# Two transformer layers on one core: dense units staged earlier and split over slots, causal scores in three banks

### Which function is being tuned?

```python
# x: (4, 512, 512) float32; 32 heads of 16; B = 4 sequences of T = 512 tokens
x = x + attention(layernorm(x)) @ ow + ob          # L0_attn: softmax over all keys, biases on q, k, v
x = x + layernorm(x) @ dequantized(q_vals, q_scales).T + bias             # L0_ffn
x = x + causal_attention(rotary(q), rotary(k), v) @ wo.T                  # L1_attn, on layernorm(x)
h = relu(s0 * (layernorm(x) @ sign(k0))) * 2       # L1_ffn: three 512x512 matrices of +1 and -1
h = relu(s1 * (scaled(h) @ sign(k1))) * 2          # scaled: the last fifth of the inputs times -4
x = x + s2 * (scaled(h) @ sign(k2))
```

### Which lines change?

- `STAGES` gives each stage a new first slot, and a sixth value, how many passes of 512 columns it may take per slot (0: one unit per slot, as before). Where it is not 0, a unit may be cut into chunks over slots, or several units may share one, and units are put as early as `first_slot` lets their inputs be there.
- For each sequence, the layer-1 stage for q, k and v (`PRE1`, `MIXED1`) directly follows the layer-0 stage after attention, and takes x from the tile on chip instead of loading it from DRAM.
- From slot 123 on, `s_banks[:, 3]` is a second dense bank. Causal score pair 0 lies in bank 2 alone (its two tiles have at most 256 columns each), pair 1 in banks 0 and 1; the order of the query tiles is turned for it, and TensorE's order of instructions in a causal slot changes.
- Unit H: ScalarE makes the relu (VectorE did), and in the last stage VectorE makes the low part (GpSimd did). Some other work moves by a slot or to another engine.

```diff
 STAGES = (
-    (START0, 0, 0, 0, FIRST), (PRE0, 0, 1, 0, 0),
-    (PRE0, 0, 2, 0, 32), (POST0, 0, 0, 1, 48),
-    (PRE0, 0, 3, 0, 64), (POST0, 0, 1, 1, 80),
-    (PRE1, 1, 0, 0, 100), (POST0, 0, 2, 1, 119),
-    (PRE1, 1, 1, 0, 134), (POST0, 0, 3, 1, 153),
-    (PRE1, 1, 2, 0, 168), (PRE1, 1, 3, 0, 186),
-    (POST1, 1, 0, 1, 205), (POST1, 1, 1, 1, 226), (POST1, 1, 2, 1, 247),
-    (POST1, 1, 3, 1, STEPS + 12),
+    (START0, 0, 0, 0, FIRST, 0), (PRE0, 0, 1, 0, 0, 0), (PRE0, 0, 2, 0, 16, 0), (LAST0, 0, 3, 0, 32, 0),
+    (POST0, 0, 0, 1, 48, 0), (PRE1, 1, 0, 0, 60, 0),
+    (POST0, 0, 1, 1, 77, 0), (PRE1, 1, 1, 0, 89, 0),
+    (POST0, 0, 2, 1, 106, 0), (PRE1, 1, 2, 0, 118, 7),
+    (POST0, 0, 3, 1, 138, 7), (MIXED1, 1, 3, 0, 138, 7),
+    (POST1, 1, 0, 1, 170, 7), (POST1, 1, 1, 1, 202, 6.5), (POST1, 1, 2, 1, 234, 5),
+    (POST1, 1, 3, 1, STEPS + 10, 0),
 )
...
+MORE_BANK = 4
+PASSES = {kind: 12 for kind in "QKVOF"} | {"H": 8, "Y": 8, "T": 2}
...
+                both = (0, MORE_BANK) if s > CAUSAL else (0,)
+                while True:
+                    free = [k for k in both if k not in on_bank or units[on_bank[k]].end < s]
+                    if free and (not share or left >= 1):
+                        break
...
+            while done < KT:
+                take = KT - done
+                if share and kind != "T" and s < STEPS:
+                    take = min(take, max(int((left + 1) // size), 0))
+                if take:
+                    chunks[s].append((len(units), done, done + take))
...
-        dense_bank = [d_bank, st_bank[0], st_bank[1], o_bank]
+        dense_bank = [d_bank, st_bank[0], st_bank[1], o_bank, s_banks[:, 3, :]]
...
+        def scores(layer, i):
+
+            if layer and i == 0:
+                return s_banks[:, 2, :].rearrange("p (u t) -> p u t", u=2)
+            at = 0 if layer else 2 * i
+            return s_banks[:, at:at + 2, :]
...
 def x_ahead(u):
 
-    post = STAGES[u.stage][3]
-    if u.kind == "T" and not post:
+    if u.kind == "T" and u.layer == 0 and not STAGES[u.stage][3]:
         return 5
...
                 def slot(s):
-                    j, now = s + LEAD, AT.get(s)
-                    if 0 <= s < STEPS:
+                    j = s + LEAD
+                    if CAUSAL <= s and j < STEPS:
+
                         shifted_tile(s, 0)
-                    if 0 <= j < STEPS:
-                        score_pair(j, 0)
-                    if 0 <= s < STEPS:
+                        score_pair(j, 0, (1,))
                         shifted_tile(s, 1)
+                        score_pair(j, 0, (0,))
...
-                    if now:
-                        dense(now)
+                    for idx, begin, end in CHUNKS[s]:
+                        dense(UNITS[idx], begin, end)
```

More of the change, by code:

```diff
@@ L88 @@
 FIRST = -18
-Unit = namedtuple("Unit", "kind layer b n slot idx bank prior stage")
+CAUSAL = STEPS // 2 - LEAD
+Unit = namedtuple("Unit", "kind layer b n slot end idx bank prior stage")
 PRE0 = [("T", 0), ("T", 1), ("T", 2), ("T", 3), ("Q", 0), ("K", 0), ("V", 0), ("Q", 1), ("K", 1), ("V", 1),
@@ L128, with first_slot @@
-UNITS = list_units()
-AT = {u.slot: u for u in UNITS}
+MORE_BANK = 4
+PASSES = {kind: 12 for kind in "QKVOF"} | {"H": 8, "Y": 8, "T": 2}
+def first_slot(ends, stage, kind, n):
+    at = lambda kind, n, stage=stage: ends.get((stage, kind, n), -99)
+    _, layer, b, _, first, _ = STAGES[stage]
+    gb = layer * B + b
+    if kind == "T":
+        return max(at("O", n) + 3, at("T", n - 1) + 1, at("F", n, stage - 1) + 4 if layer else -99)
+    if kind == "O":
+        behind = max(at(k, n, stage - 1) for k in "VFY") + 2
+        turned = at("K", 3, stage - 1) + (6 if first >= CAUSAL else 5) if STAGES[stage - 1][1] else -99
+        return max(behind, turned, BATCH * (gb + 1) + (10 if first >= CAUSAL else 9))
+    if kind == "V":
+        return max(at("T", n) + 1, BATCH * (gb - 2))
+    return at("T", n if kind == "F" else QT - 1) + 1 if kind in "QKFH" else -99
@@ new lines, in list_units @@
+def list_units():
+    units, chunks, on_bank, ends, turn, s, left = [], defaultdict(list), {}, {}, 0, 0, 0
+    for stage, (plan, layer, b, _, first, share) in enumerate(STAGES):
+        s, left = (max(s, first), share) if share else (first, 0)
+        for kind, n in plan:
+            start = max(s, first_slot(ends, stage, kind, n))
+            assert share or start == s or s >= STEPS, (stage, kind, n, start, s)
+            if start > s:
+                s, left = start, share
+            if 0 <= s < STEPS:
+                both = (0, MORE_BANK) if s > CAUSAL else (0,)
[3 more added lines that the diff above has]
+                        break
+                    s, left = s + 1, share + min(left, 2)
+                    both = (0, MORE_BANK) if s > CAUSAL else (0,)
+                bank = min(free, key=lambda k: on_bank.get(k, -1))
+            else:
+                bank, turn = turn % SIDE_BANKS, turn + 1
+            start, done, size = s, 0, PASSES[kind] // KT
+            while done < KT:
[4 more added lines that the diff above has]
+                    chunks[s].append((len(units), done, done + take))
+                done, left = done + take, left - take * (size if kind != "T" else 0.5)
+                if done < KT:
+                    s, left = s + 1, share + min(left, 2)
+            units.append(Unit(kind, layer, b, n, start, s, len(units), bank, on_bank.get(bank, -1), stage))
+            on_bank[bank] = len(units) - 1
+            ends[stage, kind, n] = s
+            if not share or s >= STEPS:
+                s, left = s + 1, share
+    return units, chunks
@@ L130 @@
+UNITS, CHUNKS = list_units()
+END = UNITS[-1].end + 1
+START_AT, DONE_AT = defaultdict(list), defaultdict(list)
+for _u in UNITS:
+    START_AT[_u.slot].append(_u)
+    DONE_AT[_u.end].append(_u)
 FIND = {(u.stage, u.kind, u.n): u.idx for u in UNITS}
@@ L136 @@
 W0_AT = {FIRST + 2: 0, FIRST + 4: 1, FIRST + 6: 2}
-ROWS_AT = {FIRST + 6: 0, FIRST + 8: 1, -2: 2}
-PLACE = {(layer, b, post): i for i, (_, layer, b, post, _) in enumerate(STAGES)}
+ROWS_AT = {FIRST + 6: 0, FIRST + 8: 1, -1: 2}
+PLACE = {(layer, b, post): i for i, (_, layer, b, post, _, _) in enumerate(STAGES)}
 def order_of(kind, idx):
@@ L181, in root_ahead, with hurried, pieces_until, freed @@
     return 2 if by_vector(u) and not STAGES[u.stage][3] else 1
+def hurried(u):
+    return u.stage == len(STAGES) - 1
 def stats_ahead(u):
     return 2 if STAGES[u.stage][3] else 3
-def pieces_until(name):
-    return max(i for i, p in enumerate(PIECES) if p[0] == name) + 1
+def pieces_until(name, n=None):
+    return max(i for i, p in enumerate(PIECES) if p[0] == name and n in (None, p[1])) + 1
+def freed(idx):
+    return sum(u.kind != "H" for u in UNITS[:idx + 1])
 def raw_slots(i):
@@ L302, in tile_free, with wait_freed, max_bank @@
         def tile_free(eng, stage, n):
[L304 to L308, removed]
+            wait(eng, x_out[n], stores_until(stage))
+            if stage and not STAGES[stage - 1][3]:
+                wait_normed(eng, UNITS[FIND[stage - 1, "T", n]])
+        def wait_freed(eng, idx):
+            if UNITS[idx].kind == "H":
+                eng.wait_ge(hid_full, order_of("H", idx) + 1)
+            else:
+                eng.wait_ge(bank_free, freed(idx))
+        def scores(layer, i):
[3 more added lines that the diff above has]
+            return s_banks[:, at:at + 2, :]
+        def max_bank(v):
+            return 2 if QT * v - 2 + LEAD >= STEPS // 2 else 0
         def pairs_until(stage):
@@ L490, in slot @@
                         spread_sums(SUMS_AT[s])
[L491 to L494, removed]
+                    for u in DONE_AT[s - 1]:
+                        if u.kind in "QK" and u.layer == 0:
+                            store_parts(u)
+                    for u in DONE_AT[s - 3]:
+                        if u.kind in "QK" and u.layer == 1:
+                            store_parts(u)
                     if s in ROWS_AT:
                         load_rows(ROWS_AT[s])
-                    if done and done.kind in ("F", "Y"):
-                        store_x(done)
+                    for u in DONE_AT[s - 1]:
+                        if u.kind in "FY":
+                            store_x(u)
                     if s in RECS_OUT_AT:
@@ L630, in slot @@
-                    for u in (AT.get(s + 2), soon):
-                        if u and u.kind == "T" and u.slot - s == root_ahead(u):
-                            reciprocal_root(u)
[L633 to L638, removed]
+                    for u in DONE_AT[s - 1]:
+                        if u.kind == "H" and not hurried(u):
+                            low_of_hidden(u)
@@ new lines, in slot @@
+                    for u in START_AT[s + 2] + START_AT[s + 1]:
+                        if u.kind == "T" and u.slot - s == root_ahead(u):
+                            reciprocal_root(u)
+                    for u in START_AT[s + 1]:
```

(115 more changed lines are left out.)

156 lines of the change are left out of this document (86 added, 70 removed).

### Where does the old version spend its time?

How to read it: one execution, slowest core, us unless ns; L and a number is a source line. 1 busy time by engine, 2 the same in 40 slices (tenths; PEclk the granted TensorE clock), 3 DMA queues, 4 the chain that set the end, 5 groups by cost and what they waited for, 6 DMA issues and landing times.

```text
span 1342.4 us, 19818 instructions
## 1 busy us (share of the span) xinstructions
PE 1216.0 (91%) x6720; PEld 671.4 (50%) x6720; DVE 905.8 (67%) x1328; ACT 649.9 (48%) x1357; POOL 532.1 (40%) x778
## 2 busy tenths in 40 slices
PE   6799889999999999989999898998998898999867
PEld 5445325554455533544445454554554454545545
DVE  5665676567855778766787768878765776776333
ACT  3165676555745566545544434444343553544311
POOL 1242331153313555135333575533236544345443
PEclk9899999999999999998979899997997898799978
DMA  7735554653457364474434545356356226225040
GB/s 218 230 110 173 144 126 118 195 153 91 120 152 211 97 171 101 124 203 112 111 81 137 181 119 140 83 168 173 89 159 198 58 74 182 58 63 148 18 125 32
DMA packets 142063, 176.09 MB, mean 131 GB/s; under 512 B 31476, under 2 KB 65908, under 8 KB 141964
## 3 DMA queue, kind: packets, MB, share of 16 engines
q1 hardware_dynamic: 141964, 174.83, 47.0%
HBM read 97.14 MB, written 76.55 MB: 129 GB/s over the span
## 4 chain that ended last, share of the span: by engine, by line
PE 68%; DVE 10%; DMA 6%; POOL 5%; ACT 5%; issue 4%; SPq 3%; POOLq 0%; DVEq 0%; ACTq 0%
PE st L928 12%; PE o L945 12%; PE d L75 10%; PE d L76 8%; PE d L77 8%; PE s L915 6%; DVE row_max L680 3%; DMA k_rows<-qk_parts 3%; ACT probs L833 2%; DMA tmp<-recs_dram 2%; PE s L955 2%; PE d L1006 2%; PE d L969 2%; POOL stage_lo L555 2%; DVE s L678 1%
## 5 line engine op out<-in xcount | busy, mean ns | idle before, releaser
L833 ACT ACTIVATE probs<-st 128x512 f32<-128x512 f32 (+3 forms) x1024 | 480.9, 518 | 484.1 <-PE st L928 479.7
L680 DVE TENSOR_REDUCE row_max<-s 128x2 f32<-128x1024 f32 (+3 forms) x512 | 519.4, 1020 | 85.1 <-PE s L915 75.5
L928 PE MATMUL st<-q_rows,k_rows 50*128 50x512 f32 (+3 forms) x1024 | 376.4, 432 | 26.9 <-ACT probs L833 16.0
L915 PE MATMUL s<-k_rows,q_rows 48*128 48x512 f32 (+3 forms) x1024 | 336.9, 428 | 18.7 <-DMA k_rows<-qk_parts 10.5
L928 PEld LDWEIGHTS st<-q_rows,k_rows 50*128 50x128 f32 x1024 | 171.7, 196 | 315.9 <-ACT probs L833 209.7
L945 PE MATMUL o<-probs,v_all 128*17 128x512 f32 (+3 forms) x2048 | 244.6, 551 | 13.9 <-POOL probs L620 13.8
L915 PEld LDWEIGHTS s<-k_rows,q_rows 48*128 48x128 f32 x1024 | 152.8, 196 | 29.6 <-DVE row_max L680 12.9
L678 DVE TENSOR_TENSOR s<-s,const 128x256 f32<-128x256 f32 x256 | 108.4, 423 | 60.0 <-PE s L915 58.8
L75 PE MATMUL d<-w_hi,xT_hi 128*128 128x512 f32 x296 | 128.6, 434 | 2.9 <-DVE tmp L733 1.9
L76 PE MATMUL d<-w_lo,xT_hi 128*128 128x512 f32 x296 | 119.9, 405 | 0.0
L77 PE MATMUL d<-w_hi,xT_lo 128*128 128x512 f32 x296 | 119.1, 402 | 0.0
(11 more groups left out here) (138 smaller groups left out, 1537.5 us busy)
## 6 DMA issues: line engine op xcount, KB each, us to landing
q_rows<-qk_parts SPq DMA_DIRECT2D x128, 192.0 KB, 3.7
k_rows<-qk_parts SPq DMA_DIRECT2D x128, 192.0 KB, 4.6
qk_parts<-stage_hi SPq DMA_DIRECT2D x32, 512.0 KB, 2.8
qk_parts<-stage_lo SPq DMA_DIRECT2D x64, 256.0 KB, 3.8
att_dram<-o_rows SPq DMA_DIRECT2D x64, 256.0 KB, 3.2
qk_parts<-stage_hi SPq DMA_DIRECT2D x64, 256.0 KB, 3.8
xa<-in_L_attn_x SPq DMA_DIRECT2D x32, 256.0 KB, 3.7
tmp<-att_dram SPq DMA_DIRECT2D x32, 256.0 KB
```

What stands on the lines that cost most here:

```text
L680: dve.reduce_max(row_max[:, v % 2, qt, first:first + 2], s_banks[:, 2 * i:2 * i + 2, 0:n], AX_X)\
L833: act.activation(probs[:, i % 2, h, q0:T], st_bank[h % 2][:, q0:T], ACT.Exp, scale=SCALE)\
L915: mm = pe.matmul(s_banks[:, bank, 0:n], q_rows[at:at + QK_ROWS, v % 3, pair, qt * P:(qt + 1) * P], k_rows[at:at + QK_ROWS, v % 3, pair, 0: ...
L928: pe.matmul(st_bank[h % 2][:, q0:T], k_rows[at:at + MAX_ROWS, v % 3, h // 2, k * P:(k + 1) * P], q_rows[at:at + MAX_ROWS, v % 3, h // 2, q ...
```

### What were the times without the change?

| what | value |
|---|---|
| median of 3 runs | 1346.07 us (1343.81 to 1346.69) |
| the profiled execution: time / span | 1344.22 us / 1342.4 us |
| TensorE busy (matmul) | 1216.0 us, 91% |
| VectorE busy | 905.8 us, 67% |
| ScalarE busy | 649.9 us, 48% |
| GpSimd busy | 532.1 us, 40% |
| granted TensorE clock, mean | 0.936 |
| HBM read / written | 97.14 MB / 76.55 MB |

### What happened to the run time?

New time over old: 1.0285, so slower.

The changed kernel takes 1385.93 us (median of 4 runs, 1382.26 to 1392.94), the kernel before 1346.38 us in the same comparison: a ratio of 1.0285, 95% interval 1.0217 to 1.0353. It is 39.6 us slower, where 76 us less were forecast. The profiled execution took 1382.26 us, its span is 1380.5 us.

The account below looks back on a forecast made before the run. TensorE was taken to bound the kernel where the change acts. Start 68, layer one 602, causal half 498 and end 88 sum to 1256 us, set at 1270 because gains never come whole; range 1235 to 1325 us.

Parts of the forecast that it names:

- Layer 0 grows by 42 us to 602: First layer's attention, 128 slots: 19 moved units at 2.0 us and 9 transposes at about 0.5 add some 42 us.
- The causal half gives back 124 us: Causal half: 498 us against 622, from less TensorE work, a faster clock and less idle time.
- 60 us of TensorE work were to go: Causal half: loses 19 units at 2.8 us and 9 transposes at 0.8, 60 us of TensorE work.
- the clock was to rise so that only 25 us were lost to it: Causal half: 562 busy us count as about 500 at full clock; 25 us added for low-clock stretches.
- the idle time was to halve (busy at 0.93 of the time): Causal half: split units, a second bank and shorter VectorE queues keep TensorE fed, 440 / 0.93 is 473 us.
- The prediction's strongest case for a slower kernel: Causal half gives back only 20 us, TensorE awaiting maxima at low clock; layer one grows 42: 1366 us; slower had 0.09.
- The end and the start: The end, 92 us, keeps its chain of DMAs and shrinks by 3 to 6 us; the start stays at 68 us.

Follow-up runs that it names:

- the two edits that helped: Changed kernel with V units between the pairs of Q and K units (stages behind 2 and 4 slots later) and the weight pieces moved later: 1333.91 us.

### Why was the prediction wrong?

The main cause of the measured outcome, slower and not faster, is two stalls that the new order put into layer 0. With both taken out, the kernel took 1333.9 us instead of 1385.9, a ratio of 0.9905 to the kernel before instead of 1.0285, and layer 0 took 614 us instead of 658. Even so it would have stayed above the forecast range (1235 to 1325 us): the largest error of the sum lies in the causal half, which gave back 22 us where 124 were forecast.

- **Layer 0 grows by 42 us to 602.** It was to grow by 2 us for each of 19 units and 0.5 us for each of 9 transposes, from a price read off slots with and without a unit. It grew by 71 us, from 587 to 658. The units are 18 and 9 by the stage lists, and the 560 us that the forecast started from end at slot 123, not 128, which shifts 24 us between the two halves but not their sum. The price held: slots 16 to 31, which got sixteen units (twelve of twelve passes and four transposes), grew by 23.6 us, where 2.0 and 0.5 us give 26. With the two stalls out, layer 0 was 27 us over the kernel before, with two units fewer in it than in the changed kernel. What was missed is the neighbourhood of the units.
- **K units right behind Q units, missed altogether.** The turned pair stays in `tmp` until ScalarE and GpSimd have split it, one slot later. A K unit in the very next slot made VectorE wait 7.2 us, TensorE with its single dense bank 5.4 us, four times in layer 0, and behind the first of them TensorE ran at a mean clock of 0.74 for 10.5 us. With V units between the pairs again (and the stages behind 2 and 4 slots later) the kernel took 1344.9 us, 41 less; the eight slots with the first of the stalls took 43.9 us for 52.2.
- **The weight pieces on top of an output stage, missed altogether.** SyncE issues every DMA in program order. Its load of the next piece waited for GpSimd, up to 8.4 us, and a load of attended rows behind it went out at 316.6 us where it goes out at 303.2 without the pieces; slots 48 to 55 took 53.8 us for 37.0. With eight of the twelve pieces 6 slots later, the kernel took 1364.1 us, 22 less, and these slots took 37.0 us again. The pieces also stood in GpSimd's own way there; the two were not tried apart.
- **The causal half gives back 124 us.** This step of the sum was the largest error, and each of its three terms failed. First, 60 us of TensorE work were to go; TensorE's busy time fell by 20 us, from 540 to 520. The forecast counted the units that left (18 of twelve passes and 9 transposes) but not the five of eight passes that came in from the end; with its own prices that leaves 48 us. And it put the new slot order and the shared score bank at nothing in work: the eight score and shifted tiles of a causal slot take TensorE 1.57 us at full clock for 1.30 before, an estimated 33 us over the 122 causal slots with both. With four score banks and the old order again they took 1.29 us. Second, the clock was to rise so that only 25 us were lost to it; it went from 0.90 to 0.91. Third, the idle time was to halve (busy at 0.93 of the time); it is 57 us for 59. The forecast took the low clock for something that better feeding heals, and so counted the moved work and the clock both as gain.
- **What a thinner causal half does.** With the early staging kept and the causal half otherwise as it was (whole units, one dense bank, four score banks), the half took 601 us with 96 units, where the kernel before took 599 us with 112: TensorE was busy 526 us for 540, but its clock was 0.84 for 0.90 and it was idle 75 us for 59. So work taken away from TensorE where it was not full was paid back by the clock and by waits. Spread units with a second bank took 571 us at 0.93, in spite of the dearer score tiles. So that part of the change pays, by 20 us of the whole; how much of it the spreading brings and how much the second bank was not tried apart.
- **The way in which the change might lose was named half right.** The prediction's strongest case for a slower kernel had layer 0 growing and the causal half giving back only 20 us (22 were measured), at 1366 us, but blamed TensorE's waits for the maxima, and slower had a chance of 0.09. These waits are 22 us in the causal half of the changed kernel and were 21 us before, so they did not grow; some of them are VectorE held up by the same rotary step (5.9 us at 720 us, where TensorE then waited 4.5 us).
- **The shared score bank.** With its second tile issued behind the weighing matmuls, where the wait for the first is over, the kernel took 1396.6 us, 11 more with overlapping intervals, and 19 more on top of the two edits that helped, as the maxima came later. The 33 us above are TensorE's time for the new order and the shared bank together, not time of the kernel; what the kernel would gain without them, and the second dense bank kept, stays open.
- **The end and the start.** 3 to 6 us less were forecast for the end, 8 were measured (91.4 to 83.5 us), with 26 units for 31 in it; the start gave 3 us more.

The Trainium skill, Perfetto Trace Analysis, section "Tensor Engine Instruction (MATMUL, LD_WEIGHTS)", notes that the vector, scalar and GpSimd engines run strictly in their order. The trace agrees: VectorE did no score maximum while it waited 7.2 us for the rotary step, though TensorE had finished one.

### What carries over to other kernels?

Before work is moved to earlier slots, list for each moved piece what its engine queues hold right beside it: a unit that needs the buffer of the unit before it wants a slot between them, and a load that waits for an engine must not stand ahead of loads that this engine itself waits for. Price the gain of a stretch at the clock it will have when it is thinner, not at the full clock: removing matmuls where TensorE is not full may give nothing, as here 16 units fewer gave 601 us for 599. Count also the units that come into a stretch, and what sharing a bank does to tiles that ran side by side. And when a large reordering comes out slower, date the same slots in both traces; stalls of a few microseconds then stand out, and can be undone one by one.

### What did the runs show of the hardware?

- With the causal half as it was and less work in it, TensorE ran at a granted clock of 0.50 for 40 us on end, busy 17.7 and 15.7 of 20 us. It begins in slots without a unit, and from 1098 to 1193 us TensorE had no wait over 0.8 us. So a long wait is not needed for a long stretch at the low level.
- A wait of 5.4 us cost the slots it fell in 8.3 us in all (52.2 for 43.9 us), as the clock was at a mean of 0.74 for 10.5 us behind it.
- Three kernels with nearly the same work in the causal half (96, 90 and 90 units) had clocks of 0.84, 0.91 and 0.93 there and took 601, 577 and 571 us.
- Two score tiles of 256 columns in two banks started together and took TensorE 0.49 us in all; in one bank, where the second waited for the first, they took 0.38 and 0.35 us one after the other.
